# Attention weights transposed by DMA in a decoder layer on one core

## The chip, the cores and the metric

The kernel runs on one core of a Trainium2 chip. The metric is the device time of one execution in microseconds (us), and the median of three runs stands for the kernel. One further execution was taken with the profiler; every row of the profile and of the trace below comes from that one.

## The reference

The layer takes 64 sequences of 128 tokens, 256 features each (8192 tokens). With `LN` for the layer norm without weights:

```
x1 = LN(x + attention(x))        # 16 heads of 16 features, fp32-like, causal mask, softmax
x2 = LN(x1 + sum over 8 experts e of gate[e] * proj_out[e] @ relu(proj_in[e] @ x1))
                                 # proj_in 512 x 256, proj_out 256 x 512; gate from ctx and itok
y  = gamma * LN(gelu(x2 @ W1[e] + b1[e]) @ Wo + bo + x2) + beta
                                 # e = argmax(x2 @ W_router), one of 4; W1 256 x 1024 each
out = LN(x2 + y)
```

The heads are split by a plain reshape, so that one head of one sequence holds 8 tokens' rows of 768 values cut into 16 pieces each. The kernel therefore moves q, k, v and the attention result through small scratch tensors in HBM to regroup them.

## The kernel before

**Stages.** The work is a software pipeline over 32 steps (`STEPS`) of two sequences (`TILES = 2`, 256 tokens), then, after all tokens have been sorted by expert with scattering DMAs into `sorted_rows`, a second stage of 35 slots for the gelu layer.

**One step.** `x_load`, `x_scale` and `x_T` bring a step's x in and turn it; `qk` and `v` are projections; `x_down_out`/`x_down_in` bring a row scale through HBM; `qk_out`, `qk_in`, `v_out`, `v_in` regroup q, k and v through HBM; `q_turn` and `scores` give the scores of sequence j, half n (8 heads) in PSUM; `mask`, `max` and `exp` make the unnormalised fp32 weights `prob[:, n]`, 128 x 1024. `P_T` (j = 0, 1; four groups of four heads each, so 8 per step) turns four 128 x 128 blocks on TensorE with an identity matrix into one PSUM bank; ScalarE copies the bank as fp16 into `PT[0]` and VectorE writes the fp16 remainder into `PT[1]`. `PV` multiplies both parts by v; `attn` divides by the sums on GpSimd (POOL); `gather_out`/`gather_in` regroup the result; `x1_*` make x1 and its transpose. Then come `hidden` (16 per step, 12 matmuls of 256 columns each) and `output` (16 per step, the same), each followed by one ScalarE and one VectorE operation on the bank (`h_hi`/`h_lo`) or one VectorE operation (`o_summed`). Three products of fp16 parts stand for one product in fp32, all through the kernel.

**Order.** Every engine's instruction order is written out in `ORDER`, a list of (name, j, n, steps ahead) for each of the queues PE, ACT, DVE, POOL and SP. In iteration `it` the piece of step `it + ahead` runs. An engine works strictly in that order and waits on semaphores inside it. `ONCE` puts one-time work, keyed (iteration, position), into the same lists; iterations before the first active piece only fix an order. All the plain DMAs of the pipeline are issued by SP.

**Weights.** 26 chunks of 512 KB (`pin` 8, `pout` 8, `w1` 8, `wo` 2) are loaded in fp32 (`load`), their largest magnitudes found (`top`), and from the resulting scale each is split into an fp16 pair on ScalarE (`whi`) and VectorE (`wlo`). Chunks 0 to 15 are needed by the first step; chunks 16 to 25 (`w1`, `wo`) only by the second stage. `w1` is then stored as pairs to HBM (`store_w1`, 4 DMAs), to be fetched again for each slot.

Of the kernel before, what the change touches and what calls it, by code (L numbers as in the profile page):

```python
# [54 lines left out]
        ("P_T", 1, 2, 1), ("hidden", 0, 6, 0), ("P_T", 1, 3, 1), ("hidden", 0, 7, 0), ("output", 0, 4, 0),
        ("output", 0, 5, 0), ("PV", 1, 1, 1), ("scores", 0, 0, 2), ("hidden", 0, 8, 0), ("hidden", 0, 9, 0),
        ("output", 0, 6, 0), ("scores", 0, 1, 2), ("output", 0, 7, 0), ("hidden", 0, 10, 0), ("output", 0, 8, 0),
        ("hidden", 0, 11, 0), ("P_T", 0, 0, 2), ("output", 0, 9, 0), ("P_T", 0, 1, 2), ("scores", 1, 0, 2),
        ("hidden", 0, 12, 0), ("x_T", 0, 0, 4), ("hidden", 0, 13, 0), ("output", 0, 10, 0), ("output", 0, 11, 0),
# [2 lines left out]
    "ACT": [
        ("exp", 1, 1, 1), ("P_T", 1, 0, 1), ("P_T", 1, 1, 1), ("hidden", 0, 2, 0), ("exp", 1, 2, 1),
        ("hidden", 0, 3, 0), ("exp", 1, 3, 1), ("x2_norm", 0, 0, -1), ("hidden", 0, 4, 0), ("hi", 0, 0, 3),
        ("hidden", 0, 5, 0), ("logits", 0, 0, -1), ("P_T", 1, 2, 1), ("hidden", 0, 6, 0), ("P_T", 1, 3, 1),
        ("mid", 0, 0, 3), ("hidden", 0, 7, 0), ("q_turn", 0, 0, 2), ("logits", 1, 0, -1), ("q_turn", 0, 1, 2),
# [1760 lines left out]
```

## Time and profile before

| | |
|---|---|
| median of 3 runs | 2285.03 us (2284.98 to 2285.36) |
| profiled execution | 2290.26 us |
| its span, first to last instruction | 2288.5 us |
| TensorE (PE) busy | 2140.6 us, 94% |
| VectorE (DVE) busy | 1903.9 us, 83% |
| ScalarE (ACT) busy | 1567.6 us, 68% |
| GpSimd (POOL) busy | 1292.8 us, 56% |

The span has three parts: a fill of about 150 us in which TensorE waits a good deal, the pipeline until about 1850 us, and the second stage from about 1890 us. The page cuts the span into 40 slices of 57.2 us, one digit per slice.

### The profile page before, as it was taken

Reading aid. Unit: us, or ns where it says so; the run is one execution under the profiler, and the core shown is the slowest. Engines: PE = TensorE matmul, PEld = TensorE weight load, DVE = VectorE, ACT = ScalarE, POOL = GpSimd, SP = SyncE. Lnnn points to the kernel's source line nnn. Section 1 sums busy time; section 2 is a strip of 40 time slices with the busy share of each in tenths; the row PEclk is TensorE's granted clock in tenths of the full one; section 3 lists DMA queues with packets and bytes.
Section 4 is the critical chain, followed back from the end, with each engine's and each line's share of the span. In section 5 each row is a group of like instructions: output and inputs, shape, how many; then the busy total and the mean of one; then the engine's idle time right before and its main releaser. Section 6 shows DMA issues by size and latency. Waiting matters only on the chain. (4 is left out here: it accounts for less than half of the span.)

```text
span 2288.5 us, 64515 instructions
## 1 busy us (share of the span) xinstructions
PE 2140.6 (94%) x21461; PEld 1926.0 (84%) x21461; DVE 1903.9 (83%) x3807; ACT 1567.6 (68%) x4395; POOL 1292.8 (56%) x1663
## 2 busy tenths in 40 slices
PE   2479999999999999999999999999999949999997
PEld 1368888999999999999899989998999938999996
DVE  3789999888998888888889888988987526888886
ACT  4666777776777767776677777767677417777775
POOL 1344556555555565566555655555555424777777
PEclk7679999999999999999999999999999979999999
DMA  8974558566566655555456656555652024444440
GB/s 201 145 151 75 88 85 170 89 89 87 88 87 91 100 99 83 83 83 83 83 83 87 90 91 87 87 86 86 89 87 48 18 84 166 141 140 142 157 146 22
DMA packets 442355, 228.48 MB, mean 100 GB/s; under 512 B 296046, under 2 KB 418416, under 8 KB 437232
## 3 DMA queue, kind: packets, MB, share of 16 engines
q1 hardware_dynamic: 428208, 196.25, 49.2%
q0 software_dynamic: 6432, 16.92, 2.5%
q10 hardware_dynamic: 7584, 13.63, 2.2%
q8 instruction: 73, 1.20, 0.2%
q14 instruction: 58, 0.48, 0.1%
HBM read 162.31 MB, written 65.20 MB: 99 GB/s over the span
## 5 line engine op out<-in xcount | busy, mean ns | idle before, releaser
L1275 PE MATMUL outp<-weights,hTh 128*128 128x256 f16 x4096 | 734.1, 273 | 6.3 <-DVE acc L1611 1.9
L1256 PE MATMUL hid<-x1Th,weights 128*128 128x256 f16 x4096 | 696.4, 273 | 2.4 <-DVE hTl L1596 2.4
L1256 PE MATMUL hid<-x1Tl,weights 128*128 128x256 f16 x2048 | 558.9, 273 | 0.0
L1275 PE MATMUL outp<-weights,hTl 128*128 128x256 f16 x2048 | 558.4, 273 | 0.0
L1070 ACT ACTIVATE hTh<-hid 128x512 f16<-128x512 f32 x512 | 303.9, 593 | 298.7 <-PE hid L1256 284.4
L1275 PEld LDWEIGHTS outp<-weights,hTh 128*128 128x128 f16 x4096 | 400.6, 98 | 52.3 <-issue 4.8
L1256 PEld LDWEIGHTS hid<-x1Th,weights 128*128 128x128 f16 x4096 | 391.4, 98 | 45.7 <-issue 1.8
L1596 DVE SCALAR_TENSOR_TENSOR hTl<-hid,hTh 128x512 f16<-128x512 f32 x512 | 347.3, 679 | 67.1 <-ACT hTh L1070 67.1
L1053 ACT ACTIVATE prob<-prob,neg_max 128x128 f32<-128x128 f32 x1024 | 395.7, 391 | 4.3 <-DVE neg_max L1546 4.3
L881 POOL TENSOR_SCALAR gate_of<-tokT 128x128 f32<-128x128 int32 x512 | 269.0, 538 | 37.0 <-issue 17.7
L1057 ACT ACTIVATE PTh<-small 128x512 f16<-128x512 f32 x256 | 152.0, 594 | 177.4 <-PE small L1221 177.2
L1256 PEld LDWEIGHTS hid<-x1Tl,weights 128*128 128x128 f16 x2048 | 200.4, 98 | 23.8
L1275 PEld LDWEIGHTS outp<-weights,hTl 128*128 128x128 f16 x2048 | 200.4, 98 | 23.5 <-issue 1.0
L1550 DVE TENSOR_TENSOR PTl<-small,PTh 128x512 f16<-128x512 f32 x256 | 175.1, 684 | 52.6 <-ACT PTh L1057 47.8
L1611 DVE SCALAR_TENSOR_TENSOR acc<-outp,gate,acc 128x256 f32<-128x256 f32 x448 | 210.0, 473 | 5.7 <-PE outp L1275 5.3
L893 POOL TENSOR_TENSOR product<-x,router_r 128x1024 f32<-128x1024 f32 x64 | 156.5, 2445 | 99.0 <-ACT x L1036 92.0
L1308 PE MATMUL hid<-qkT,weights 128*128 128x256 f16 x1680 | 208.4, 275 | 2.1 <-DVE qkT L1711 1.5
L1100 ACT ACTIVATE q_turn<-hid,bias,down 128x256 f32<-128x256 f32 x280 | 141.9, 556 | 84.3 <-PE hid L1308 84.3
L1053 ACT ACTIVATION_READ_ACCUMULATOR prob<-prob,neg_max 128x1 f32 x1024 | 195.6, 191 | 0.0
L1308 PEld LDWEIGHTS hid<-qkT,weights 128*128 128x128 f16 x1680 | 165.3, 99 | 22.8 <-issue 2.7
L884 POOL TENSOR_TENSOR gate_of<-gate_of,ctxT 128x512 f32<-128x512 f32 x128 | 164.4, 1285 | 10.7
L1221 PE MATMUL small<-ident,prob 128*128 128x128 f32 x1024 | 158.8, 279 | 6.6 <-ACT prob L1053 5.5
(198 smaller groups left out, 4428.5 us busy)
## 6 DMA issues: line engine op xcount, KB each, us to landing
qkT<-qk_scratch SPq DMA_DIRECT2D x384, 128.0 KB
weights<-w_pairs SPq DMA_DIRECT2D x35, 1024.0 KB, 4.8
qk_scratch<-parts SPq DMA_DIRECT2D x96, 256.0 KB
qkT<-sorted_rows SPq DMA_DIRECT2D x35, 260.0 KB, 4.9
x_sb<-in_x SPq DMA_DIRECT2D x32, 256.0 KB, 6.4
x_down_r<-x_down_scratch SPq DMA_DIRECT2D x64, 128.0 KB, 5.2
v_scratch<-v_tok SPq DMA_DIRECT2D x64, 128.0 KB
v_h<-v_scratch SPq DMA_DIRECT2D x64, 128.0 KB, 5.2
```

The costliest lines, as they stand in the source:

```text
L881: found = pool.tensor_scalar(gate_of[:, e, :], tokT[:, j, :], e, None, ALU.is_equal)
L884: pool.tensor_tensor(gate_of[:, some, :], gate_of[:, some, :], ctxT[:, j, None, :].to_broadcast([P, 4, P]), ALU.mult).then_inc(gate_weighe ...
L893: pool.tensor_tensor(product[:, :, :], x2[:, j, None, 0:D].to_broadcast([P, E2, D]), router_r[:, :, :], ALU.mult).then_inc(logit_products, 1)
L1053: act.activation(prob[:, h, g, :], prob[:, h, g, :], ACT.Exp, bias=neg_max[:, h, g:g + 1], scale=1.0, accum_out=row_sum[:, h, g:g + 1]).th ...
L1070: act.activation(hT[0][:, e % 2, 2 * half:2 * half + 2, :].rearrange("p c t -> p (c t)"), hid[n % 2][:, :], ACT.Relu).then_inc(h_hi, 1)
L1221: mm = pe.transpose(bank[:, g * P:(g + 1) * P], prob[:, n // 2, 4 * (n % 2) + g, :], ident[:, :])
L1256: mm = pe.matmul(hid[n % 2][:, c * T:(c + 1) * T], pin(w, k, first), x1T[v][:, k, :], start=(m == 0), stop=(m == len(terms) - 1))
L1275: mm = pe.matmul(outp[n % 2][:, 0:D], hT[w][:, e % 2, c, j * P:(j + 1) * P], second("pout", v, e * C1 + c), start=(m == 0), stop=(m == len ...
L1308: mm = pe.matmul(hid[q % 2][:, c * T:(c + 1) * T], w1(b, w, k, (2 * q + c) * P), x2T[:, i % 2, v, k, :], start=(m == 0), stop=(m == len(te ...
L1550: dve.tensor_tensor(PT[1][:, n % 2, :, :].rearrange("p h t -> p (h t)"), small_of(key)[:, :], PT[0][:, n % 2, :, :].rearrange("p h t -> p ...
L1596: dve.scalar_tensor_tensor(out=hT[1][chunk].rearrange("p c t -> p (c t)"), in0=hid[n % 2][:, :], scalar=0.0, in1=hT[0][chunk].rearrange("p ...
L1611: dve.scalar_tensor_tensor(out=acc[:, j, :], in0=outp[n % 2][:, 0:D], scalar=gate[:, j, e:e + 1], in1=acc[:, j, :], op0=ALU.mult, op1=ALU. ...
```

## The change

`P_T` goes from PE, ACT and DVE. In its place: `P_hi` on ScalarE (4 per step) writes the fp16 part of `prob[:, n]`, 128 x 1024, to `P_half[0]`; `P_lo` on POOL (4 per step) writes the remainder to `P_half[1]`; `P_turn` on SP (4 per step) issues two transposing DMAs, SBUF to SBUF, 128 x 1024 fp16 (256 KB) each. `PV` waits for them. `mask` of the next sequence waits for `P_lo` instead of the TensorE transposes.

The new tiles take the places of weight chunks, so that `w1` and `wo` (chunks 16 to 25) no longer have a home of their own while the pipeline runs: they are loaded in iterations 0 to 3 for their magnitudes, loaded again (`load2`) in iterations 5 to 8, split there, and stored in 8 DMAs, through two pairs of buffers. The row scale `x_down_r` is brought in once instead of twice, and the `qk` operation on DVE becomes two of half the size. `v_out` is issued for each sequence by itself. `x_load` runs five steps ahead instead of four. The orders of all engines are new.

```diff
     "PE": [
-        ("scores", 1, 1, 1), ("x1_T", 0, 0, 0), ("P_T", 0, 2, 1), ("output", 0, 12, -1), ("output", 0, 13, -1),
...
+        ("scores", 0, 0, 2), ("output", 0, 3, 0), ("hidden", 0, 7, 0), ("output", 0, 4, 0), ("PV", 1, 0, 1),
...
     "POOL": [
-        ("gates", 1, 0, 1), ("logits", 1, 0, -1), ("lo", 0, 0, 3), ("attn", 1, 0, 1), ("attn", 1, 1, 1),
...
+        ("P_lo", 1, 1, 1), ("logits", 0, 0, -1), ("gates", 1, 0, 1), ("logits", 1, 0, -1), ("attn", 1, 0, 1),
+        ("attn", 1, 1, 1), ("x_scale", 0, 3, 4), ("gates", 1, 1, 1), ("P_lo", 0, 0, 2), ("v_rest", 0, 0, 2),
+        ("lo", 0, 0, 3), ("x1_sum", 0, 0, 1), ("v_lo", 0, 0, 2), ("x1_root", 0, 0, 1), ("P_lo", 0, 1, 2),
+        ("scatter", 0, 0, -1), ("gates", 0, 0, 2), ("gates", 0, 1, 2), ("attn", 0, 0, 2), ("P_lo", 1, 0, 2),
+        ("attn", 0, 1, 2), ("x2_root", 0, 0, 0),
     "SP": [
...
+        ("residual", 0, 0, 1), ("gather_out", 1, 0, 1), ("v_out", 1, 0, 3), ("gather_in", 1, 0, 1),
+        ("v_out", 0, 0, 3), ("x_down_out", 0, 0, 4), ("gate_load", 0, 0, 2), ("P_turn", 0, 0, 2), ("qk_out", 0, 0, 3),
+        ("v_in", 0, 0, 3), ("P_turn", 0, 1, 2), ("x_load", 0, 0, 5), ("x_down_in", 0, 0, 4), ("qk_in", 0, 0, 3),
+        ("P_turn", 1, 0, 2), ("gather_out", 0, 0, 2), ("P_turn", 1, 1, 2), ("gather_in", 0, 0, 2),
...
     "ACT": {
-        (-4, 33): [("top", 2), ("top", 3), ("load", 8), ("load", 9), ("top", 4), ("wq_hi", 0), ...
+        (-12, 3): [("top", 15)],
+        (-10, 6): [("whi", 0)],
+        (-10, 25): [("wq_hi", 1)],
...
+                        if name == "P_turn":
+                            wait(sp, P_lo, s * 2 * TILES + 2 * j + n + 1)
+                            sp.sem_inc(settled, 1)
+
+                            wait(sp, turned["PV"], s * 2 * TILES + 2 * (j - 1) + n + 1)
+                            sp.sem_inc(settled, 1)
+                            for k in range(2):
+                                sp.dma_start_transpose(PT[k][:, n, :, :], P_half[k][:, n, :]).then_inc(P_turned[n], 16)
...
+                        if name == "P_lo":
+                            wait(pool, P_hi, s * 2 * TILES + 2 * j + n + 1)
+
+                            wait(pool, P_turned[n], (s * TILES + j) * 32)
+                            pool.sem_inc(settled, 1)
+                            pool.tensor_tensor(P_half[1][:, n, :], prob[:, n, :, :].rearrange("p h t -> p (h t)"), P_half[0][:, n, :],
+                                               ALU.subtract).then_inc(P_lo, 1)
...
-                if name == "P_T":
-                    wait_turned(act, s, key)
-                    act.activation(PT[0][:, n % 2, :, :].rearrange("p h t -> p (h t)"), small_of(key)[:, :],
-                                   ACT.Copy).then_inc(PT_hi, 1)
+                if name == "P_hi":
+                    wait(act, exps_done, s * 16 * TILES + 16 * j + 8 * n + 8)
+
+                    wait(act, P_turned[n], (s * TILES + j) * 32)
+                    act.sem_inc(settled, 1)
+                    act.activation(P_half[0][:, n, :], prob[:, n, :, :].rearrange("p h t -> p (h t)"), ACT.Copy).then_inc(P_hi, 1)
...
-                if name == "P_T":
-                    for g in range(4):
-                        mm = pe.transpose(bank[:, g * P:(g + 1) * P], prob[:, n // 2, 4 * (n % 2) + g, :], ident[:, :])
...
-                    wait(dve, turned["P_T"], s * 4 * TILES + 4 * (j - 1) + 2 * n + 2)
+                    wait(dve, P_lo, s * 2 * TILES + 2 * (j - 1) + n + 1)
...
-                if name == "P_T":
-                    wait(dve, PT_hi, s * 4 * TILES + 4 * j + n + 1)
-                    dve.tensor_tensor(PT[1][:, n % 2, :, :].rearrange("p h t -> p (h t)"), small_of(key)[:, :],
-                                      PT[0][:, n % 2, :, :].rearrange("p h t -> p (h t)"),
-                                      ALU.subtract).then_inc(PT_lo, 1)
```

## Rows read from the trace of the kernel before

**Rows 1.** The page: busy time by engine, then PE's 40 slices in tenths.
```profile
PE 2140.6 (94%) x21461; PEld 1926.0 (84%) x21461; DVE 1903.9 (83%) x3807; ACT 1567.6 (68%) x4395; POOL 1292.8 (56%) x1663
...
PE   2479999999999999999999999999999949999997
```

**Rows 2.** Windows: start:end, length, engine busy (count), granted clock, DMA share, GB/s.
```profile
0.00:50.00 50.00, 9.49 (x43) 6.12 (x43) 15.77 (x40) 23.68 (x41) 7.56 (x36) 0.83 0.81 221
50.00:100.00 50.00, 21.86 (x133) 15.45 (x134) 34.69 (x50) 30.51 (x75) 10.22 (x13) 0.53 0.98 117
100.00:150.00 50.00, 31.72 (x254) 24.70 (x253) 40.40 (x58) 31.22 (x93) 26.58 (x36) 0.68 0.89 176
...
200.00:250.00 50.00, 47.48 (x475) 42.31 (x474) 45.03 (x98) 33.49 (x100) 27.45 (x37) 0.97 0.42 53
```

**Rows 3.** Windows again: one step of the pipeline (PE, PEld, DVE, ACT, POOL).
```profile
1003.41:1056.61 53.20, 53.20 (x554) 48.23 (x550) 46.15 (x88) 37.77 (x118) 30.19 (x38) 1.00 0.56 89
```

**Rows 4.** Waits of PE from 500 to 1500 us: total, times, longest.
```profile
PE outp L1275 <- issue: 1.0, 2, 0.8
```

**Rows 5.** Timeline of PE: start, length, instruction, merged.
```profile
1007.19 0.60 PE L1221 MATMUL small<-ident,prob 128*128 128x128 f32 x4
1007.63 0.27 PE L1275 MATMUL outp<-weights,hTh 128*128 128x256 f16 x1
```

**Rows 6.** Groups of instructions: busy us, mean ns of one, idle before.
```profile
L1550 DVE TENSOR_TENSOR PTl<-small,PTh 128x512 f16<-128x512 f32 x256 | 175.1, 684 | 52.6 <-ACT PTh L1057 47.8 <-issue 0.2
L1057 ACT ACTIVATE PTh<-small 128x512 f16<-128x512 f32 x256 | 152.0, 594 | 177.4 <-PE small L1221 177.2
L854 POOL TENSOR_TENSOR parts<-qk,parts 128x1024 bf16<-128x1024 f32 x32 | 68.2, 2132 | 132.4 <-ACT parts L1007 132.4
L1515 DVE TENSOR_TENSOR qk<-small,x_down_r 128x512 f32<-128x512 f32 x64 | 65.2, 1023 | 72.0 <-PE small L1211 45.9 <-DMA x_down_r<-x_down_scratch 26.1
L1007 ACT ACTIVATE parts<-qk 128x1024 bf16<-128x1024 f32 x32 | 33.8, 1057 | 14.5 <-DVE qk L1533 14.5
```

**Rows 7.** Timeline of the SP queue, one step (14 rows and the next step's first).
```profile
1003.41 1.20 SPq L686 DMA_DIRECT2D x_down_r<-x_down_scratch  x2
...
1007.10 5.46 SPq L706 DMA_DIRECT2D qkT<-qk_scratch  x12
...
1040.74 0.37 SPq L738 DMA_DIRECT2D attn<-attn_scratch  x1
...
1048.18 8.15 SPq L716 DMA_DIRECT2D v_scratch<-v_tok  x2
1056.61 1.21 SPq L686 DMA_DIRECT2D x_down_r<-x_down_scratch  x2
```

**Rows 8.** What the SP queue waited for over the span: total, times, longest.
```profile
SPq L731 <- POOL attn_h L847: 816.5, 61, 27.4
```

**Rows 9.** Windows: a stretch of the second stage.
```profile
1950.00:2000.00 50.00, 50.00 (x460) 45.05 (x458) 41.19 (x93) 38.55 (x70) 37.34 (x48) 1.00 0.46 154
```

**Rows 10.** DMA queues: packets, MB, share of 16 engines.
```profile
q1 hardware_dynamic: 428208, 196.25, 49.2%
```

**Rows 11.** One line's DMAs (`gather_out`, 128 KB each): issue ns, landing us.
```profile
L731 SPq DMA_DIRECT2D attn_scratch<-attn_h x64: 319/337/431, 107.6 to 1787.5; - x64
...
DMA to landing us min/median/max: 1.7/1.8/13.4
```

**Rows 12.** Timelines of the fill: PE, ACT and DVE.
```profile
21.94 0.39 PE L1211 MATMUL small<-xTh,wqkvh 128*128 128x256 f16 x1 [6.92 <-DVE wqkvl L1369]
...
18.83 0.92 ACT L971 ACTIVATE wqkvh<-hTl,up 128x768 f16<-128x768 f32 x1
...
48.87 1.04 ACT L977 ACTIVATE product<-weights 128x1024 bf16<-128x1024 f32 x1
...
37.48 1.92 DVE L1515 TENSOR_TENSOR qk<-small,x_down_r 128x512 f32<-128x512 f32 x2 [15.59 <-DMA x_down_r<-x_down_scratch]
```

**Rows 13.** One line (`gate_scale`, once a step): ns, first and last start.
```profile
L1571 DVE TENSOR_SCALAR gate<-gate_raw,down x32: 223/224/1034, 154.1 to 1818.3; 128x16 f32<-128x16 f32 x32
```

More of the change, by code:

```diff
@@ L55 @@
[L55 to L59, printed above, removed]
@@ L61 @@
+        ("output", 0, 6, 0), ("hidden", 0, 10, 0),
     ],
     "ACT": [
[L63 to L66, printed above, removed]
@@ L67 @@
[L67 to L71 removed]
+        ("hidden", 0, 15, -1), ("q_turn", 1, 1, 1), ("x1_T", 0, 0, 0), ("hidden", 0, 0, 0), ("exp", 1, 0, 1),
@@ L96 @@
+        ("scatter", 0, 0, -1), ("gates", 0, 0, 2), ("gates", 0, 1, 2), ("attn", 0, 0, 2), ("P_lo", 1, 0, 2),
+        ("attn", 0, 1, 2), ("x2_root", 0, 0, 0),
     ],
     "SP": [
-        ("x_load", 0, 0, 4), ("qk_in", 0, 0, 2), ("gather_out", 0, 0, 1), ("v_in", 0, 0, 2), ("gather_out", 1, 0, 1),
-        ("gather_in", 0, 0, 1), ("residual", 0, 0, 1), ("gather_in", 1, 0, 1), ("gate_load", 0, 0, 2),
-        ("x_down_out", 0, 0, 4), ("qk_out", 0, 0, 3), ("v_out", 0, 0, 3), ("x_down_in", 0, 0, 4),
+        ("residual", 0, 0, 1), ("gather_out", 1, 0, 1), ("v_out", 1, 0, 3), ("gather_in", 1, 0, 1),
@@ new lines @@
+        (-112, 0): [("load", 6)],
+        (-109, 39): [("top", 3)],
+        (-106, 36): [("load", 7)],
+        (-63, 2): [("top", 4)],
+        (-62, 1): [("top", 5)],
+        (-62, 6): [("load", 8)],
+        (-60, 17): [("load", 9)],
+        (-47, 32): [("load", 10)],
+        (-47, 36): [("top", 6)],
+        (-44, 18): [("load", 11)],
+        (-41, 14): [("top", 7)],
+        (-38, 18): [("wq_hi", 0)],
+        (-35, 36): [("top", 8)],
+        (-35, 38): [("load", 12)],
+        (-33, 1): [("load", 13)],
@@ new lines @@
+        (0, 46): [("wlo", 14)],
+        (0, 47): [("wlo", 15)],
+        (0, 65): [("top", 16)],
+        (1, 26): [("top", 17)],
+        (2, 12): [("top", 18)],
+        (2, 15): [("top", 19)],
+        (2, 47): [("top", 20)],
+        (2, 54): [("top", 21)],
+        (3, 11): [("top", 22)],
+        (3, 47): [("top", 23)],
+        (4, 11): [("top", 24)],
+        (4, 24): [("top", 25)],
+        (4, 54): [("red", 1)],
+        (6, 37): [("part", 1), ("scale", 1)],
+        (6, 40): [("wlo", 16)],
@@ L422, in decoder_layer @@
         bias = sb("bias", [P, WBUF, C2])
+        P_half = [weights[:, VALUES + 2 + k, :, :] for k in range(2)]
+        PT = [weights[:, VALUES + 4 + k, :, :].rearrange("p n (h t) -> p n h t", h=8) for k in range(2)]
         x2T = qkT[:, 0, :, :].rearrange("p c t -> p (c t)")[:, 0:4 * DK * T].bitcast(F16).rearrange(
@@ L457, in decoder_layer @@
         scales = sem("scales")
-        w1_stored = sem("w1_stored")
+        w1_stored = [sem(f"w1_stored{b}") for b in range(2)]
         settled = sem("settled")
@@ L490, in decoder_layer @@
         sums_inverted = sem("sums_inverted")
-        PT_hi = sem("PT_hi")
-        PT_lo = sem("PT_lo")
+        P_hi = sem("P_hi")
+        P_lo = sem("P_lo")
+        P_turned = [sem(f"P_turned{n}") for n in range(2)]
         pv_summed = sem("pv_summed")
@@ L580, in turned_value @@
             name, j, n = key
-            per = {"P_T": 4, "PV": 2}
+            per = {"PV": 2}
             if name in per:
@@ L773, in _ @@
             pad_regions()
-            sp.wait_ge(w1_stored, 16 * E2)
+            for b in range(2):
+                sp.wait_ge(w1_stored[b], 16 * WPARTS["w1"] // 2)
             sp.wait_ge(padded, 16 * (E2 + 1))
```

340 lines of the change are left out of this document (180 added, 160 removed).

## The prediction

> **What bounds the kernel now.** I read the busy shares first. PE leads with 94%, and its slices stand at 9 from the fifth on, save the two between the stages [rows 1]; so the question is where PE is really full. The windows answer it: in the fill it works 63 of 150 us, at 200 us it is at 47.5 of 50 [rows 2], and in a step of the middle it is at 53.20 of 53.20 us with the clock granted in full [rows 3]. Busy alone could hide gaps, since overlapping matmuls are merged; the list of waits says no, as its longest entry in 1000 us of the middle is 1.0 us [rows 4]. The step is thus the sum of PE's instructions: 53.2 us. The once-a-step row gives the same from outside, 31 periods between 154.1 and 1818.3 us, 53.7 us on average [rows 13]. Whatever leaves PE in the middle comes off the time at its full price, as long as nothing else needs over 53.2 us per step. The others need 46.15 (DVE), 37.77 (ACT) and 30.19 us (POOL) of it, and the DMA engines 0.56 of it, 29.8 us [rows 3]. The SP queue issues for 21.3 us a step (the 14 rows between 1003.41 and 1056.61 us, summed) [rows 7] and for the most part of the rest waits for the attention result, 816.5 us in all [rows 8].
>
> **What leaves PE.** Four transposes show 0.60 us, but the next matmul starts 0.44 us after the first of them [rows 5]; the tail is overlapped, so 0.44 us is the price. Eight such groups make 3.52 us a step, and the PE sum becomes 49.7 us. Over the 31 periods that PE bounds this is -109 us. I don't count those of the fill, where PE waits anyway.
>
> **The other engines.** DVE loses 8 x 0.684 = 5.5 us and gains little from cutting each 1.023 us `qk` operation in two (I take 0.3 us a step): 46.15 - 5.5 + 0.3 = 41 us, 82% of 49.7. ACT loses 8 x 0.594 = 4.8 us and gains four `P_hi`, of the shape of L1007 at 1.057 us, 4.2 us: 37.2 us, 75%. POOL gains four `P_lo`, the very shape of L854 at 2.132 us, 8.5 us: 38.7 us, 78% [rows 3, 6]. None is over 49.7, and DVE was fed well enough at 87%. But three engines now lie within 13 us of PE, each in a fixed order, so I expect some waits to come back: I allow 1% of the step, 0.5 us, +15 us in all.
>
> **The transposing DMAs** are the unknown; no row shows one. There are eight a step, 256 KB each, and each price has two sides. On the DMA engines the lower end is the rate of large pieces: 154 GB/s at a share of 0.46 is 335 GB/s when full [rows 9], so 0.78 us each, 6.3 us a step, and the engines end at 36.1 of 49.7 us. The upper end is a packet for each 256 bytes, 1024 of them, at this kernel's mean: 0.492 x 16 x 2288.5 us / 428208 = 42 ns [rows 10], so 2.7 us each, 21.5 us a step, 51.3 in all: just above PE, below 53.2. On the SP queue the lower end is a plain DMA, 5.46 us / 12 = 0.46 us; the upper one is `v_out`, whose two DMAs of 2048 small pieces hold the queue for 8.15 us, 4.1 us each [rows 7]. `x_down_in` gives 0.6 us back. So SP ends between 20.7 + 3.7 = 24.4 and 20.7 + 32.6 = 53.3 us a step. I take half of `v_out`, 2.0 us, as there are half as many small pieces (8 per partition instead of 16): 36.7 us. With the 31.9 us that SP spends waiting now, that fits if its waits are shorter. Its edge is (53.2 - 20.7) / 8 = 4.06 us each; above that the step is slower than now.
>
> A plain small DMA lands in 1.8 us [rows 11]. The Trainium skill (Advanced Engine Details and Errata, X-Bar Transpose (TRN2)) says that such DMAs run nearly as fast as plain ones, 350 to 400 GB/s; by it, an estimate, eight cost 6.0 us a step, and the sum would be that of PE. No row here shows a transpose, so the trace neither bears this out nor speaks against it.
>
> **The waits added.** `P_turn` sits in SP's order behind `P_lo` (POOL) and the previous `PV` (PE). Behind it wait `qk_out`, `v_in`, `x_load`, `x_down_in`, `qk_in` and the gathers, hence `q_turn` on ACT and x1 for the next step's `hidden`. They lie about one step ahead of their users, so a few us are hidden; a standing lag of SP isn't. `mask` now waits for `P_lo`, and all of DVE stands behind `mask`, and PE's banks behind DVE. `P_hi` waits for the previous turn of its half; half a step (25 us) covers a landing of a few us.
>
> **The fill.** ACT now comes to `wq_hi` 1 only after all 16 `top` and `whi` 0. Before, it ran at 18.83 us and the first `qk` matmul at 21.94 us, while the last `top` ran at 48.87 us; but DVE could use that `qk` only at 37.48 us, for want of `x_down_r` [rows 12]. Put behind the weights, the first `qk` comes at about 50 us: some 12 us late. Part comes back, since the later transfers no longer meet the weight loads (DMA share 0.81 and 0.98 in the first 100 us [rows 2]). The first steps also pay `P_hi` + `P_lo` + a landing, 1.06 + 2.13 + 2 us, for the 0.44 + 0.59 + 0.68 us of a `P_T`, some 3.5 us on a latency chain. I take +10 us (0 to +35).
>
> **The late weights.** Their ten `top`, `whi` and `wlo` leave the stretch around 200 us, where PE idles 2.5 us in 50 [rows 2]. I take -6 us (0 to -8). They are loaded twice: ten more DMAs of 512 KB, 1.6 us each at 335 GB/s [rows 9], hidden while the DMA engines are at 0.7; with no room there they would cost 16 us. Drain and second stage: 0.
>
> **Sum.** -109 + 15 + 10 - 6 = -90 us against the profiled execution (2290.3 us, 1.8 us outside the span). Its time stands 5.2 us above the median of the runs, so 2285 - 90 = 2195 us.
>
> **Rivals.**
> (A) PE stays the bound: 2195 us, own range 2165 to 2230. For it: all sums above are under 49.7. Chance 0.60.
> (B) SP or the DMA engines set a step between 51 and 53 us, with transposes of 3.8 to 4 us each on SP or at the upper packet price on the engines. At the 51.3 us of the latter it is -1.9 x 31 + 10 - 6 = -55 us: 2230 us; the case reaches to 2280. Chance 0.11.
> (C) Nothing gained within 0.2%, the step at about 53.2 us by the same bound: 2285 us. Chance 0.06.
> (D) A transposing DMA holds the queue longer than `v_out`. At 5 us each, SP needs 60.7 us a step, +7.5 x 31 = +232 us: 2517 us. It decides from 4.06 us each on. For it: the second `v_out` shows that many small pieces can block SP. Against it: `gather_in`, also 2048 small pieces, leaves SP in 0.37 us (L738) [rows 7]. Chance 0.12.
> (E) POOL becomes late. It idles 23.0 us a step now, by waiting in order. If 16 us of that stay, its step is 38.7 + 16 = 54.7 us, +1.5 x 31 = +47 us: 2332 us. It decides from 14.5 us of remaining waits on. Against it: those waits are for other engines' results and shrink when POOL is late itself. Chance 0.07.
> (F) The eight 128 x 128 blocks of a DMA go through one after another, each at the price of a small landing, 1.8 us [rows 11]: 14.4 us each, 115 us a step, +62 x 31 = +1920 us: 4200 us. Chance 0.04.
> The Trainium skill (VectorE: DVE Perf Modes, The three transpose paths) speaks against the change in this way: 1309 ns for a 128 x 128 block by DMA, 390 ns by TensorE. By it, an estimate, 64 blocks would need 84 us a step, over the 53.2; the trace has TensorE's block at 0.11 us.
>
> **From the cases to the numbers.** A measurement of this kernel can tell about 0.2% from no change. Faster is A and B, 0.71; same is C, 0.06; slower is D, E and F, 0.23. The range goes from 2160 (A with no new waits and the fill at 0) to 2340, which takes in B, C and most of E.
>
> **What would show it.** Right: a step of about 50 us between `gate_scale` rows, PE full in the windows of the middle, `P_lo` near 2.1 us, SP under 45 us a step. Wrong: PE waiting for `small` behind a DMA of `PT`, or for `x1`, `mask` waiting for `P_lo`, SP rows of 4 us and more at `P_turn`, or a fill that ends well after 150 us.

## The result and the profile after

The changed kernel takes 2258.55 us, the median of 4 runs (2256.85 to 2263.78), against 2285.2 us of the kernel before on the same chip: a ratio of 0.989, 95% interval 0.9875 to 0.9905. It is faster by 27 us, or 1.1%, where 90 were forecast. The profiled execution has a span of 2256.6 us, 31.9 us less than the 2288.5 of before.

The page of the kernel after (busy time by engine, PE's slices) answers to [rows 1]; the windows after it (columns as in [rows 2]) show the first 150 us and one step of the middle, as [rows 2, 3] do.

```profile
PE 2036.1 (90%) x20437; PEld 1809.9 (80%) x20437; DVE 1855.3 (82%) x3615; ACT 1551.5 (69%) x4267; POOL 1560.1 (69%) x1791
...
PE   1359999999999999999999999999999949999997
```

```profile
0.00:50.00 50.00, 9.53 (x46) 6.46 (x46) 13.38 (x32) 26.28 (x40) 5.79 (x34) 1.00 0.65 200
50.00:100.00 50.00, 13.97 (x85) 10.42 (x86) 28.53 (x52) 26.14 (x58) 15.04 (x13) 0.61 0.65 130
100.00:150.00 50.00, 18.88 (x191) 15.23 (x190) 38.41 (x55) 32.41 (x93) 38.64 (x42) 0.60 0.93 156
...
859.16:910.87 51.71, 50.72 (x531) 45.43 (x530) 46.86 (x90) 37.65 (x116) 39.23 (x45) 1.00 0.77 131
```

The step shrank from 53.8 to 51.7 us, and PE is no longer full in it: 50.72 of 51.71 us. ACT and POOL stand where the forecast put them (37.65 for 37.2, 39.23 for 38.7). DVE doesn't: 46.86 us for 41. What PE waits for in 300 to 1700 us answers to [rows 4] (total, times, longest):

```profile
PE small L1304 <- DVE x L1549: 18.5, 24, 1.7
PE outp L1347 <- DVE acc L1675: 16.0, 9, 3.1
PE hid L1328 <- DVE hTl L1664: 11.7, 25, 2.5
PE outp L1347 <- DVE acc L1679: 7.0, 2, 5.2
```

All of these are for DVE; no wait for a transposing DMA is among them. The once-a-step row (first line, for [rows 13]) already tells more: `gate_scale` works on the same 128 x 16 numbers as before, and its median went from 224 to 1402 ns. The other lines are the transposing DMA on SP and `P_lo` on POOL.

```profile
L1639 DVE TENSOR_SCALAR gate<-gate_raw,down x32: 218/1402/2152, 154.2 to 1783.1; 128x16 f32<-128x16 f32 x32
L772 SPq DMA_TRANSPOSE weights<-weights x256: 1232/1313/5915, 90.2 to 1747.1; - x128
L918 POOL TENSOR_TENSOR weights<-prob,weights x128: 2108/2128/2139, 87.9 to 1743.5; 128x1024 f16<-128x1024 f32 x128
```

The starts of the 32 `gate_scale` rows cut the pipeline into 31 periods. In four groups, us, with what PE's 3.52 us a step alone would make of the kernel before, and with two kernels of the experiments below:

| periods | before | before - 3.52 each | after | thin `P_lo` | both edits (timed) |
|---|---|---|---|---|---|
| first start | 154.1 | | 154.2 | 151.1 | 153.0 |
| 1 to 5 | 277.4 | 259.8 | 266.2 | 255.8 | 260.9 |
| 6 to 9 (late weights) | 215.7 | 201.6 | 228.2 | 214.6 | 229.2 |
| 10 to 28 | 1025.6 | 958.7 | 992.3 | 955.2 | 962.5 |
| 29 to 31 | 145.6 | 135.0 | 142.1 | 139.7 | 142.0 |
| all 31 | 1664.2 | 1555.1 | 1628.9 | 1565.4 | 1594.6 |

So 73.8 us of the expected 109 are missing: 6.4 at the start, 26.6 in the four periods of the late weights, 33.6 in the long middle and 7.1 at the end. Behind the last `gate_scale` the kernel takes 473.5 us instead of 470.2.

**Where DVE's time came from.** Timelines of the kernel after, at two places in the middle, DVE first and POOL below (start, length, instruction):

```profile
1065.97 1.40 DVE L1639 TENSOR_SCALAR gate<-gate_raw,down 128x16 f32<-128x16 f32 x1
...
1090.82 1.72 DVE L1713 SCALAR_TENSOR_TENSOR index<-is_top,choice 128x8 f32<-128x8 f32 x1
...
1095.26 1.22 DVE L1722 TENSOR_TENSOR oh<-index,index_min 128x8 bf16<-128x8 f32 x1
```

```profile
1065.20 2.13 POOL L918 TENSOR_TENSOR weights<-prob,weights 128x1024 f16<-128x1024 f32 x1
...
1090.39 2.13 POOL L918 TENSOR_TENSOR weights<-prob,weights 128x1024 f16<-128x1024 f32 x1 [2.56 <-ACT weights L1135]
...
1094.32 2.14 POOL L925 TENSOR_TENSOR parts<-qk,parts 128x1024 bf16<-128x1024 f32 x1
```

Add start and length: 1067.37 against 1067.33, 1092.54 against 1092.52, 1096.48 against 1096.46. Each of the three small operations ends when POOL's does. The first two fall under `P_lo`, the new work; the third under `lo`, which was there before and has been moved. I compared every DVE operation between 859 and 1066 us with the shortest of its kind in the kernel before and in the run with a thin `P_lo`: 17 operations standing alone in the record are longer by 0.2 us or more, 19.0 us in sum, and all 17 end within 0.05 us of a POOL `TENSOR_TENSOR`; the four pairs of `x1_norm` (L1549 below) in the same stretch are longer by 1.8 us each, under `P_lo` too. The two choices of the router (`index`, `oh`) and `x1_norm` over the span, after first (minimum/median/maximum ns):

```profile
L1713 DVE SCALAR_TENSOR_TENSOR index<-is_top,choice x32: 155/1710/1730, 231.8 to 1835.0; 128x8 f32<-128x8 f32 x32
L1722 DVE TENSOR_TENSOR oh<-index,index_min x32: 155/1224/1278, 236.2 to 1835.4; 128x8 bf16<-128x8 f32 x32
L1549 DVE TENSOR_SCALAR x<-x,mv_n,rstd_n x64: 398/404/2209, 138.4 to 1773.0; 128x256 f32<-128x256 f32 x64
```

```profile
L1645 DVE SCALAR_TENSOR_TENSOR index<-is_top,choice x32: 148/150/1251, 234.5 to 1866.6; 128x8 f32<-128x8 f32 x32
L1654 DVE TENSOR_TENSOR oh<-index,index_min x32: 123/133/167, 244.2 to 1867.0; 128x8 bf16<-128x8 f32 x32
L1477 DVE TENSOR_SCALAR x<-x,mv_n,rstd_n x64: 393/410/495, 133.7 to 1801.2; 128x256 f32<-128x256 f32 x64
L1501 DVE TENSOR_SCALAR x_down<-x_pow,down x32: 206/873/1155, 12.6 to 1638.2; 128x2 f32<-128x2 f32 x32
```

The last line is the one that could have been read before: a 128 x 2 operation at a median of 873 ns and a minimum of 206. In the kernel before it starts at 1043.06 and ends at 1043.93, with POOL's `gate_of` product at 1043.91:

```profile
1043.06 0.87 DVE L1501 TENSOR_SCALAR x_down<-x_pow,down 128x2 f32<-128x2 f32 x1
```

```profile
1042.64 1.27 POOL L884 TENSOR_TENSOR gate_of<-gate_of,ctxT 128x512 f32<-128x512 f32 x1
```

That is theory 1: a small DVE operation of these kinds that begins while such a POOL operation runs lasts until that one's end, and the new `P_lo`, 2.13 us four times a step, makes this dear. The Trainium skill (SBUF — State Buffer, Who interferes with whom) has a rule for it: DVE and GpSimd share one pair of ports, whichever comes first holds it for its whole instruction and the other is blocked, and it says it of DVE instructions with two SBUF inputs and of the two-port modes of copy, cast and tensor_scalar, not of reductions. The trace agrees: the stretched ones are of these kinds, while `gate_sum`, a reduction of 128 x 1024 from SBUF, takes 1201 to 1220 ns in all its 64 executions.

### The profile page after: what moved, and what is told of

Read it like the earlier page. It is cut to its first block and busy times, and to the rows that moved or that the text cites. A ratio compares the mean times of both kernels' runs of the same rounds, so it can differ in the third digit from the quotient of the medians.

```text
span 2256.6 us, 61413 instructions
## 1 busy us (share of the span) xinstructions
PE 2036.1 (90%) x20437; PEld 1809.9 (80%) x20437; DVE 1855.3 (82%) x3615; ACT 1551.5 (69%) x4267; POOL 1560.1 (69%) x1791
## 5 line engine op out<-in xcount | busy, mean ns | idle before, releaser
L1347 PE MATMUL outp<-weights,hTh 128*128 128x256 f16 x4096 | 742.7, 273 | 24.9 <-DVE acc L1675 17.3
L1147 ACT ACTIVATE hTh<-hid 128x512 f16<-128x512 f32 x512 | 297.9, 588 | 302.0 <-PE outp L1347 162.7
L918 POOL TENSOR_TENSOR weights<-prob,weights 128x1024 f16<-128x1024 f32 x128 | 272.4, 2128 | 115.3 <-ACT weights L1135 109.5
L952 POOL TENSOR_SCALAR gate_of<-tokT 128x128 f32<-128x128 int32 x512 | 274.2, 545 | 26.0 <-issue 5.9
L964 POOL TENSOR_TENSOR product<-x,router_r 128x1024 f32<-128x1024 f32 x64 | 151.5, 2368 | 49.0 <-issue 23.1
L1612 DVE SCALAR_TENSOR_TENSOR prob<-score,mask 128x1024 f32<-128x1024 f32 x128 | 155.6, 1215 | 31.2 <-PE score L1253 27.2
L985 POOL DMA_INDIRECT sorted_rows<-x,dest x64 | 66.0, 1031 | 133.2 <-DVE dest L1700 90.3
```

Of the source, the lines that this page charges most:

```text
L918: pool.tensor_tensor(P_half[1][:, n, :], prob[:, n, :, :].rearrange("p h t -> p (h t)"), P_half[0][:, n, :], ALU.subtract).then_inc(P_lo, 1)
L952: found = pool.tensor_scalar(gate_of[:, e, :], tokT[:, j, :], e, None, ALU.is_equal)
L1147: act.activation(hT[0][:, e % 2, 2 * half:2 * half + 2, :].rearrange("p c t -> p (c t)"), hid[n % 2][:, :], ACT.Relu).then_inc(h_hi, 1)
L1347: mm = pe.matmul(outp[n % 2][:, 0:D], hT[w][:, e % 2, c, j * P:(j + 1) * P], second("pout", v, e * C1 + c), start=(m == 0), stop=(m == len ...
L1612: dve.scalar_tensor_tensor(out=prob[:, n, :, :], in0=score[:, :, :], scalar=SCORE_SCALE, in1=mask[:, None, :].to_broadcast([P, 8, P]), op0 ...
```

## Experiments

Each was taken beside runs of the kernel before, which lay between 2283.9 and 2294.9 us. A time with no range is that of one execution. Steps are read from windows over five periods, divided by five.

### Thin `P_lo`

The subtraction does 2 of 1024 columns; the remainder part of the attention weights is left out. Its wait, its place and the DMAs stay.

```diff
-pool.tensor_tensor(P_half[1][:, n, :], prob[:, n, :, :].rearrange("p h t -> p (h t)"), P_half[0][:, n, :],
+pool.tensor_tensor(P_half[1][:, n, 0:2], prob[:, n, 0, 0:2], P_half[0][:, n, 0:2],
```

> The changed kernel, with P_lo on GpSimd cut from 1024 columns to 2 per half (the remainder of the attention weights is left at zero, so that part of the computation is missing). All transposing DMAs and waits stay. Theory 1 (GpSimd's 8.5 us a step of P_lo hold VectorE up, whose short SBUF operations then last until the GpSimd operation ends, and TensorE waits behind VectorE): gate_scale goes back from 1.4 to about 0.22 us, VectorE's busy time falls by about 4 us a step, the steady step falls from 51.7 to 50.3 to 50.7 us, the time by about 1.2 x 31 = 37 us and the three long steps: 2205 to 2225 us. Rival (SP or the DMA engines set the pace): the step stays at 51.7 us, about 2258 us.

2191.75 us, against 2283.98 of the kernel before. Windows of five periods, the kernel before, after, and with the thin `P_lo`:

```profile
808.46:1077.78 269.32, 269.14 (x2808) 244.51 (x2806) 238.07 (x471) 191.47 (x597) 159.07 (x207) 1.00 0.56 89
```

```profile
859.16:1117.67 258.51, 253.56 (x2647) 227.10 (x2646) 234.58 (x441) 188.78 (x576) 195.97 (x221) 1.00 0.76 130
```

```profile
822.58:1073.89 251.31, 251.31 (x2647) 227.04 (x2646) 205.50 (x441) 187.60 (x577) 158.00 (x220) 1.00 0.80 133
```

POOL's time falls by 7.6 us a step, as it must. DVE's falls by 5.8 us, from 46.9 to 41.1, though not one of its operations was changed, and 41.1 is what the forecast had put. PE is full again, at 50.3 us a step, 3.6 less than before. Operation by operation, a step loses 1.8 us in the two `x1_norm`, 1.6 in choice 2 (`index`), 1.2 in `gate_scale`, 1.1 in choice 4 (`oh`) and 0.5 in `x_down`; `gate_scale` is back at a median of 227 ns. The time is even 13 us below what theory 1 expected. It doesn't yet tell coincidence (operations that happen to fall under one another) from occupancy (POOL being busy), since both go with POOL's work.

### `P_lo` on VectorE

The same subtraction, whole, as four more operations in VectorE's order; POOL does none of it.

```diff
+                if name == "P_lo":
+                    wait(dve, P_hi, s * 2 * TILES + 2 * j + n + 1)
...
+                    dve.tensor_tensor(P_half[1][:, n, :], prob[:, n, :, :].rearrange("p h t -> p (h t)"), P_half[0][:, n, :],
+                                      ALU.subtract).then_inc(P_lo, 1)
```

> The changed kernel, with P_lo moved from GpSimd to VectorE (four operations of 128 x 1024 a step), behind the ScalarE operation that it needs. Theory 1: VectorE gains 4 x 1.2 = 4.8 us of work and loses about 4 us of waiting inside its short operations, so that it is busy about as long as now; the step ends between 51 and 52.5 us, 2240 to 2280 us. Rival (GpSimd's load is harmless): VectorE is at 51 us and over, the step at 53 us or more, 2300 us or more.

2289.86 us, 10 us above the expected range. A five-period window and PE's longest wait in 300 to 1700 us:

```profile
872.12:1134.61 262.49, 255.16 (x2647) 226.20 (x2646) 242.06 (x462) 188.27 (x576) 162.34 (x200) 1.00 0.70 127
```

```profile
PE hid L1322 <- DVE hTl L1665: 42.7, 54, 4.5
```

`gate_scale`, choice 2 and `x1_norm` are short again (0.23, 0.15 and 0.40 us in the window); choice 4 isn't, at 1.65 us under `lo`. DVE stands at 48.4 of 52.5 us, and PE waits for it. Against the kernel after, DVE has only 1.5 us more a step, with the whole subtraction on top. That subtraction takes 1.23 us alone, but one of the four in each step takes 3.2. The rows show why, and show both directions (DVE, then POOL):

```profile
926.54 1.23 DVE L1620 TENSOR_TENSOR weights<-prob,weights 128x1024 f16<-128x1024 f32 x1
929.65 3.21 DVE L1620 TENSOR_TENSOR weights<-prob,weights 128x1024 f16<-128x1024 f32 x1
```

```profile
926.75 1.08 POOL L889 TENSOR_TENSOR offset_n<-minus_mean,rstd_n 128x2 f32<-128x2 f32 x1 [0.21 <-POOL minus_mean L896]
929.42 2.35 POOL L958 TENSOR_TENSOR product<-x,router_r 128x1024 f32<-128x1024 f32 x1 [1.41 <-ACT x L1105]
```

The second subtraction starts 0.23 us after POOL's `product` and ends 1.09 us behind it: it takes the rest of POOL's operation and then nearly its own time. So it isn't only small operations that are held; in a small one the own time is hardly seen. Where DVE is first, POOL's 128 x 2 operation lasts until DVE's end, 1.08 us instead of the 0.19 us that it takes elsewhere.

### Late splits thin

The fp16 splits of the ten late chunks do 2 columns, and the stores take chunk 0: the second stage's weights are left out. Second loads, stores and all waits stay.

```diff
-act.activation(chunk_pair(m, 0), chunk_values(m), ACT.Copy, scale=up[:, w:w + 1]).then_inc(chunk_hi, 1)
+cols = slice(0, WCHUNK if m < EARLY else 2)
+act.activation(chunk_pair(m, 0)[:, cols], chunk_values(m)[:, cols], ACT.Copy, scale=up[:, w:w + 1]).then_inc(chunk_hi, 1)
```

> The changed kernel, with the fp16 split of chunks 16 to 25 cut to 2 of 1024 columns (their values are not prepared: that part of the computation is missing), all their loads, stores and waits kept. Theory 2 (the ten late splits, put into steps that TensorE and VectorE fill, cost about 20 us in iterations 5 to 9): the four long steps of 56.6, 57.6, 60.6 and 53.4 us fall to 52 to 54, the time to 2235 to 2245 us. Rival (their second loading and the stores in SP's order cost this): the long steps stay, 2255 us.

2256.16 us. The four periods take 222.4 instead of 228.2 us: the splitting itself costs some 6 us, not 20. (One kernel run twice, below, gave 232.1 and 229.2 for these four, so some 3 us can't be told.) PE's wait of 5.2 us for the `acc` behind a late half is 2.4 us here.

### A third transposing DMA

Each `P_turn` issues a third DMA of the same size into a tile that nobody reads, and everything that waits for the turn waits for it as well.

```diff
+sp.dma_start_transpose(third[:, n, :, :], P_half[0][:, n, :]).then_inc(P_turned[n], 16)
```

> The changed kernel, with a third transposing DMA of 256 KB in each P_turn, into a tile that nobody reads; four more a step. Rival (SP or the DMA engines set the pace): SP is held 5 us a step longer and the DMA share rises from 0.75 to 0.85, the step grows by 1 us or more, 2290 us or more. Theory 1: the step stays within 0.3 us of 51.7, 2255 to 2268 us.

2273.18 us, 5 us above the expectation. The window over four steps:

```profile
859.00:1066.00 207.00, 203.06 (x2120) 181.90 (x2119) 188.01 (x353) 151.23 (x461) 156.94 (x177) 1.00 0.87 154
```

PE, DVE, ACT and POOL do what they do in the kernel after (203.04, 187.98, 151.21 and 156.98 us there), and the DMA share goes from 0.77 to 0.87: 20.7 us for 16 transposes, about 1.3 us each. Half as many transposes again cost the steady step nothing, so neither SP nor the DMA engines set it. In periods 6 to 9, where the queues are crowded, they cost 10 us (238.3 for 228.2). The first `gate_scale` comes at 160.4 us, but that start lies anywhere between 151 and 160 us in these runs, 153.0 and 153.7 for one kernel run twice and 160.1 for its near twin, and I read nothing from it.

### The kernel before with POOL busier

Four subtractions of the shape of `P_lo` a step, for nobody, in the kernel before.

```diff
+pool.tensor_tensor(extra[:, :], flat, weights[:, 0, 0, :], ALU.subtract)
```

> The kernel before (its transposes still on TensorE, 53.75 us a step, GpSimd 31.1 us busy of it) with four GpSimd subtractions of 128x1024 fp16 elements more in each step, written to a tile that nobody reads: nothing waits for them, and GpSimd comes to 31.1 + 4 x 2.13 = 39.6 us of 53.75, no more than in the kernel after. Theory (a short VectorE operation between SBUF tiles that starts while such a subtraction runs lasts until the subtraction ends): the new subtractions stretch short VectorE operations here too, where they fall together: VectorE's time in a step grows by 1 to 4 us over the 48.98 of before, its small operations (gate_scale 224 ns, the router's choices 0.13 to 0.15 us, x1_norm 448 ns) show a mean of 1 us or more in one or more of their lines, and the step grows by 0.3 to 1.5 us; time 2295 to 2330 us. Rival (what slows the kernel after is that its TensorE needs the weights in fp16 earlier, or the two transposing DMAs; GpSimd's operations cost nothing that nobody waits for): VectorE within 0.5 us of 48.98, the step at 53.75, time 2284 to 2290 us.

2299.73 against 2284.62 us. The expectation took 48.98 for DVE's time a step in the kernel before; DVE's is 47.6 us in the five-period window above, where 48.9 is the column of the weight loads. With the extra work:

```profile
869.63:1140.28 270.65, 269.55 (x2808) 244.63 (x2806) 239.01 (x472) 190.86 (x597) 198.38 (x220) 1.00 0.56 87
```

Timelines, DVE and POOL:

```profile
891.47 0.98 DVE L1653 SCALAR_TENSOR_TENSOR index<-is_top,choice 128x8 f32<-128x8 f32 x1
912.30 0.87 DVE L1640 CAST dest<-dest_sum 128x2 int32<-128x2 f32 x1
```

```profile
890.28 2.14 POOL L856 TENSOR_TENSOR extra<-router_r,weights 128x1024 f16<-128x1024 f32 x1
...
911.02 2.12 POOL L856 TENSOR_TENSOR extra<-router_r,weights 128x1024 f16<-128x1024 f32 x1
```

The stretching comes with operations that no one waits for (892.45 against 892.42, 913.17 against 913.14), in a kernel without the change. In the five periods choice 2 grows from a mean of 0.15 to 0.98 us, `dest` from 0.16 to 0.87 and each `x1_norm` from 0.45 to 0.72, 2.1 us a step together. But `rest` (`qk<-qk,bqk,parts`), which fell under POOL's `product` in the kernel before (2.58 us for one), no longer does, and gives 1.9 us back. So DVE's time grows by 0.2 us a step, not by 1 to 4, and the typical period stays at 53.8 us. POOL, with 39.7 us a step, as busy as in the kernel after, leaves PE at 269.55 of 270.65 us. Occupancy alone doesn't do it. The span is 9.5 us longer than in the profile of before, 7.7 of them in the first five periods; I have not followed them further.

### POOL waits for `x1_norm`

```diff
                         if name == "P_lo":
+                            if j == 0 and n == 1:
+                                wait(pool, x1_ready, s * TILES)
```

> The kernel after, where GpSimd waits for the end of x1_norm (all of the step's tiles) before the subtraction of j=0, second half. Theory: x1_norm falls back from a mean of 1304 ns to 400 to 500 ns, the waits of TensorE's small transposes for x1_norm (18.5 us in 300 to 1700) go below 6 us, and the step falls by 0.4 to 0.9 us, to 50.8 to 51.3; time 2230 to 2247 us. Rival (GpSimd's lateness sets the step, and a wait more in its queue makes it later): step 51.7 or more, time 2255 to 2290 us.

2252.73 us, 6 above the expectation. `x1_norm` is cured, and another operation has taken its place (medians 404 to 407 ns with the maximum down from 2209 to 414; `dest`, 154 ns in the kernel after, now 1604):

```profile
L1552 DVE TENSOR_SCALAR x<-x,mv_n,rstd_n x64: 401/407/414, 137.4 to 1767.1; 128x256 f32<-128x256 f32 x64
L1703 DVE CAST dest<-dest_sum x32: 158/1604/1611, 243.6 to 1830.8; 128x2 int32<-128x2 f32 x32
```

DVE's time is unchanged (234.56 us in five periods), and the step is 51.2 to 51.3 us. The wait of the small transposes is gone; half a microsecond a step is what its removal is worth.

### Three DVE operations moved

```diff
-        ("hidden", 0, 11, -1), ("mask", 1, 0, 1), ("choose", 0, 4, -2), ("output", 0, 9, -1), ("hidden", 0, 12, -1),
+        ("choose", 0, 4, -2), ("hidden", 0, 11, -1), ("mask", 1, 0, 1), ("output", 0, 9, -1), ("hidden", 0, 12, -1),
...
-        ("qk", 0, 0, 3), ("gate_scale", 0, 0, 0), ("x2_aggr", 0, 0, -1), ("x_scale", 0, 1, 4), ("hidden", 0, 2, 0),
-        ("qk", 0, 1, 3), ("hidden", 0, 3, 0), ("x_scale", 0, 2, 4), ("output", 0, 0, 0), ("hidden", 0, 4, 0),
...
+        ("qk", 0, 0, 3), ("x2_aggr", 0, 0, -1), ("x_scale", 0, 1, 4), ("hidden", 0, 2, 0), ("qk", 0, 1, 3), ("gate_scale", 0, 0, 0),
...
-        ("gate_sum", 1, 0, 1), ("choose", 0, 2, -1),
+        ("choose", 0, 2, -1), ("gate_sum", 1, 0, 1),
```

> The kernel after, with only the order of VectorE's work changed in three places: two of the router's choices and the scaling of the gates are moved to where GpSimd is not in its subtraction (choice 2 ahead of gate_sum, choice 4 to the head of the list, gate_scale behind the second qk). Same work on every engine. Theory: these three fall from means of 1.72, 1.22 and 1.45 us to below 0.6 us together in most steps, VectorE's time per step falls from 46.9 by 1.5 to 3.5 us, and the step by 0.3 to 1.0 us, to 50.7 to 51.4; time 2225 to 2250 us. Rival (the short operations only absorb idle time of VectorE; what TensorE waits for is elsewhere): VectorE's time falls but the step stays at 51.7, time 2252 to 2262 us. A second way to miss: another short operation takes their place under the subtraction; then the sum of the short operations is unchanged.

2230.4 us, in the expected range, and the step at 50.6 us is just below its own. Five periods:

```profile
853.09:1105.99 252.90, 252.19 (x2649) 227.32 (x2647) 221.19 (x442) 188.10 (x576) 196.57 (x220) 1.00 0.74 132
```

Against the kernel after, PE, ACT and POOL have the same work and, within 0.3 us a step, the same times, POOL's 39.3 us among them. Only the order of DVE's work differs, and DVE is 2.7 us a step shorter, the step 1.1 us. The three moved operations go from 4.4 to 0.94 us a step (below 0.6 was expected; `oh` still meets the end of a `P_lo`, at 0.57), and another small one, `x_pow<-x_top`, has come under a `P_lo`, 1.24 us for 0.28. This tells the two theories apart: coincidence sets the step, POOL's occupancy doesn't.

### Both edits

The wait and the moves together, once, and then four times more.

> Both edits of the two runs before in the kernel after: the GpSimd wait and the three moved VectorE operations. The whole computation is done. Theory: the step comes near that of the run with a thin subtraction (50.3 us): 50.3 to 51.0; time 2205 to 2230 us, faster than the kernel before by 2.4 to 3.5%. Rival (GpSimd's occupancy of 39 us, not the coincidence, sets the step): step 51.5 or more, time 2250 us or more.

> The kernel with both edits once more, timed against the kernel before. Expected 2226 to 2234 us, ratio 0.975 to 0.978 (the kernel after: 0.989).

The first execution took 2228.32 us; the four have a median of 2224.78 us (2221.76 to 2227.24) against 2286.04, a ratio of 0.9735, 95% interval 0.9719 to 0.9751, a little better than expected. The whole computation is done, and the kernel beats both the one before and the one after. In the profile of the four:

```profile
847.00:1098.27 251.27, 251.27 (x2648) 227.07 (x2646) 219.64 (x442) 188.38 (x576) 196.36 (x220) 1.00 0.75 133
```

PE is full at the 50.3 us of the thin `P_lo`, although POOL does all its 39.3 us. DVE still carries 2.8 us a step of stretching (43.9 against 41.1), which is now covered.

### The late weights: thin second loads, and spread

From the kernel with both edits: second loads of 2 of 128 partitions (weights of the second stage are left out), and, in another kernel, one chunk a step in iterations 6 to 16 instead of ten in four.

```diff
+                rows = slice(0, 2 if again else P)
+                sp.dma_start(to[rows], src[rows]).then_inc(chunk_loaded[m], 16)
```

```diff
-        (5, 12): [("load2", 16)],
-        (5, 14): [("load2", 17)],
-        (6, 0): [("load2", 18), ("store", 16)],
...
+        (7, 0): [("store", 16)],
...
+        (6, 1): [("load2", 16)],
+        (7, 1): [("load2", 17)],
```

> The kernel of the run with both edits, where the second loads of the ten late weight chunks bring 2 of 128 partitions (the rest of each chunk keeps what lay there: part of the weights of the second stage is left out); splits and stores stay. In that kernel the four steps of the late weights take 59.0, 52.8, 62.0 and 58.3 us, 30 us more than four steady ones, with single pairs of transposing DMAs at 8.1 to 8.8 us on SP behind a load where they take 2.6 alone. Theory (the bytes on the queue in front of the transposes cost it): these steps fall by 12 to 22 us together, time 2205 to 2217 us. Rival (the places of the halves in the orders cost it: VectorE waits 10 us for ScalarE's halves there, and the splits themselves take room): less than 6 us, time 2222 to 2230 us.

> The kernel of the run with both edits, with the late weights spread: one chunk a step in iterations 6 to 16, instead of ten in four; load behind the residual's load, ScalarE's half later in the same iteration, VectorE's half in the next, the store at the head of the one after. The whole computation is done, with the same work. Both theories of the late weights (bytes in front of the transposes, places in the orders) expect a gain: the excess over steady steps falls from 30 us to 5 to 15 us over the ten steps, time 2203 to 2218 us, 3.0 to 3.6% faster than the kernel before. Rival (each chunk costs what it costs, wherever it lies, since TensorE is the bound only by a little): excess 25 us or more, time 2223 us or more.

Thin loads: 2227.46 us, as the rival had it, periods 6 to 9 at 227.9. The bytes in front of the transposes are not it; that theory fell. Spread: 2236.26 us (2232.17 to 2247.75) against 2289.14, ratio 0.9784 (0.9751 to 0.9817). No gain against both edits, again as the rival had it: 9.2 us came out of periods 6 to 9 (220.0), and 11.8 went into 10 to 28 (974.3) and 3.5 into 1 to 5. Yet it isolates something: its sixth period, with none of the splits, second loads or stores in it, takes 63.4 us, 13 over a steady one. What lies there is the finding of the late scales, a chain that goes to PE and back to DVE (DVE, then POOL):

```profile
475.47 0.28 DVE L1509 TENSOR_REDUCE top_row<-outp 3x1 f32<-3x128 f32 x1 [2.39 <-PE outp L1223]
...
476.48 0.16 DVE L1520 COPY top5a<-outp 128x3 f32<-128x3 f32 x1 [0.47 <-PE outp L1227]
476.67 1.98 DVE L1522 SCALAR_TENSOR_TENSOR top5a<-top5a 128x1 f32<-128x1 f32 x1
478.69 2.27 DVE L1527 TENSOR_SCALAR pow<-top5a 128x3 f32<-128x3 f32 x1
```

```profile
476.52 2.12 POOL L930 TENSOR_TENSOR weights<-prob,weights 128x1024 f16<-128x1024 f32 x1
478.60 2.34 POOL L976 TENSOR_TENSOR product<-x,router_r 128x1024 f32<-128x1024 f32 x1
```

Two operations on one and three numbers per partition wait out two POOL operations, 4 us, while nothing else of DVE can pass. PE pauses 5.7 us behind this chain (4.77 of them at once, until 483.02 us) and 2.15 us behind an `acc` at 427 us, in a period in which it is busy 55.5 us.

### POOL waits for the late scales

From both edits; one subtraction more waits for the scales. It was meant to be the one that stretches the chain.

```diff
+                            if j == 1 and n == 1 and it_is(s, 8):
+                                pool.wait_ge(scales, 20)
```

> The kernel with both edits, where the subtraction of j=1, second half, waits in one step alone (s = 8) for the late weights' scales. In that kernel one of VectorE's small operations of these scales (down, normally 0.17 us) takes 1.78 us and ends with that subtraction, and the step takes 59.0 us. Theory (the chain between TensorE and VectorE that finds the late scales sets this step, and the coincidence is part of it): the step falls by 1.5 to 3 us, time 2222 to 2228 us. Rival (later GpSimd delays the transposes of that step by as much): the step at 58.5 us or more, time 2227 to 2233 us.

2229.57 us (2224.47 to 2232.88), ratio 0.9745 (0.9729 to 0.9762): not told apart from both edits. The edit missed its target. The subtraction beside the chain is the 32nd of 128, that of j = 1, second half, in step s = 7; the edit holds the one of s = 8, at 537.2 us, when the scales are long there. So the pair meets as before (DVE, then POOL):

```profile
477.14 1.98 DVE L1515 SCALAR_TENSOR_TENSOR top5a<-top5a 128x1 f32<-128x1 f32 x1
```

```profile
476.99 2.12 POOL L923 TENSOR_TENSOR weights<-prob,weights 128x1024 f16<-128x1024 f32 x1
```

This is in effect the kernel with both edits once more, and it tells nothing of the theory or of its rival. The three profiles show how loosely the two meet: the one that is stretched is `top5a` here and in the profile of the four executions of both edits (2.00 us, period 61.4), `down` in the first (1.78 us, period 59.0), and the period is 59.3 here. What the chain would cost without any stretching stays open.

## Why the prediction was wrong

**What PE sheds: right.** Eight groups of 0.44 us were to come off each step. From 53.9 us a step in the five periods of before, the thin `P_lo` and both edits come to 50.3, 3.6 less. The forecast's 49.7 came from a window of 53.20 us that was no whole period. (PE's slices stand at 9 from the fourth on, not the fifth; nothing hangs on it.)

**The step that failed** is the one under "The other engines": the new load of each engine was the sum of its rows as they stood alone, and the fixed orders were then allowed "1% of the step, 0.5 us, +15 us in all". The 41 us for DVE holds as a number (41.1 with the thin `P_lo`), in part by luck: DVE's time in whole periods of before is 47.6 us, not 46.15, and the same subtraction from it gives 42.4; the rest is stretching that the kernel before already paid and the thin one doesn't (`rest` 1.4 us and `x_down` 0.7 us less a step). Beside the new POOL work DVE needs 46.9. What the allowance has to be set against is the difference between the kernel after and the thin one, 63.5 us over the 31 periods: 10.4, 13.6, 37.1 and 2.4 us in the four groups of the table. With some of the coincidences moved off, 34.3 us of it come back, 29.8 of them in periods 10 to 28. That the thin kernel's 2191.75 us stands beside the forecast 2195 is luck in part as well: of the terms of the sum only PE's is in it, and the late weights still cost 13.0 us there.

**The late weights: wrong in sign.** -6 us was counted, for work that left the stretch around 200 us. The four periods it went to are 26.6 us longer than PE's shedding would make them. The prediction priced only the bytes of the second loads, which the thin loads show to be nearly free (227.9 us for 229.2 and 232.1). The splits cost 6 us, and PE pauses 5.7 us behind the finding of the scales in the spread kernel. Each such one-time operation stands in an order in which PE has no slack, and waits for another engine: in the kernel after, one VectorE half waits 4.27 us for ScalarE's, and PE, which needs the `acc` behind it, pauses 5.23 us, as it does with the thin `P_lo` (5.2 us). With that kernel 13.6 of the 26.6 us go, the part of POOL's new work; how the other 13.0 divide between splits, scales and orders I could not settle.

```profile
563.31 1.28 DVE L1475 SCALAR_TENSOR_TENSOR weights<-weights,up 128x1024 f16<-128x1024 f32 x1 [4.27 <-ACT weights L1059]
```

```profile
566.08 0.40 PE L1347 MATMUL outp<-weights,hTh 128*128 128x256 f16 x1 [5.23 <-DVE acc L1679]
```

**The fill: smaller than counted.** PE does 42.4 us of work in the first 150 instead of 63, as the late `qk` would have it, but the first `gate_scale` comes at 154.2 us for 154.1. +10 was counted, and 0.1 found there, within a scatter of 151 to 160 us between the runs, with at most 6.4 us more in periods 1 to 5, which go with the thin `P_lo` (255.8 us).

**The last periods: not PE's.** 31 periods were priced at 3.52 us each, but periods 29 to 31 took 52.0, 49.4 and 44.2 us in the kernel before and 47.7, 49.0 and 45.4 after: only the first of them fell. 7.1 us of the forecast are missing there, 4.7 of them with the thin `P_lo` too.

**The transposing DMA: inside its bounds, and cheaper than taken.** On SP it takes 1.31 us (2.0 taken, 0.46 to 4.1 bounded), on the DMA engines about 1.3 us (0.78 to 2.7), and lands in a median of 5.3 us. SP issues for 27.6 us in the step from 859.16 us, where 36.7 were taken. Rivals B and D thus fell, and F with them. The Trainium skill (Advanced Engine Details and Errata, X-Bar Transpose (TRN2)) would have it, by its lower 350 GB/s an estimate, at 0.75 us on the engines; the third DMA measures 1.3. The 1309 ns that the Trainium skill (VectorE: DVE Perf Modes, The three transpose paths) gives for a 128 x 128 block is no price per block here: an instruction of eight blocks takes 1.31 us on the queue, and lands in about half of eight times 1309 ns.

**The rivals.** None of the six was it. E, POOL becoming late, is nearest: POOL's new work is the cause, but POOL's time is as forecast and PE's waits are for DVE. The step of 51.7 us and the time of 2258.55 us lie in the bands of B (51 to 53 us, 2230 to 2280 us), but not by its mechanism: neither SP nor the DMA engines set the step.

**A second leak that stays open.** Every seventh period of the middle (13, 20, 27) takes 54.8 to 55.0 instead of 51.7 us, some 10 us of the 33.6. Five to six us before it begins, the second scattering DMA of the step starts some 4.2 us late on POOL, against 0.30 elsewhere, with nothing before it that the profile shows; POOL's work comes late behind it, and PE waits 3.07 us for an `acc`.

```profile
1163.92 0.96 POOL L985 DMA_INDIRECT sorted_rows<-x,dest  x1 [4.17 <-issue]
```

The same late start is in the kernel before (7.6 to 9.3 us, before the same three periods) and with the thin `P_lo` (4.00 before period 20), where no period stands out by more than 0.3 us, so slack on POOL covers it. With both edits it is still paid: 53.4, 55.2 and 53.4 us for 50.3. What it is was not tried.

## What to carry to other kernels

Work given to GpSimd is not free for VectorE, even where neither waits for the other: ask which VectorE operations will start under the new instruction, the small ones above all, for each of them can last until its end, and place them or the new one accordingly. Look in the profile of before for small operations whose median is far above their minimum, and compare their ends with GpSimd's; where they agree, this cost is already being paid. One-time work put into a pipeline whose TensorE is full cost its waits here, and hardly its bytes, so price the chain between the engines.
